# Attention factor b moved from p into the adjacency-weighted features, p as one max from a PSUM row, weight product in quarter steps from tiles loaded first, all orders and banks new

## The chip, the cores and the metric

The kernel runs on the 8 cores of one Trainium2 chip. The batch of 32 is split: each core computes 4 samples (n = 0 to 3) with no traffic between cores. The time is that of the slowest core, in microseconds of the device.

## What is computed

A sample is x of 256 channels by 512 features. The chain has two graph layers, each behind a normalization with relu, and a residual add:

```python
h = relu(layernorm(x))
# layer 0: attention over the 512 features, adj as the output weight
q = einsum('c,bcn->bn', wq, h);  k = einsum('c,bcn->bn', wk, h)
s = q[:, None, :] + k[:, :, None];  s = where(s > 0, s, 0.01 * s)
att = softmax(s, axis=-1)
x = x + relu(einsum('oc,bcm->bom', adj, einsum('bcn,bmn->bcm', h, att)) + bm)
h = relu(layernorm(x))
# layer 1: two kernels over the 256 channels, masked by adj without its diagonal
z_l = h @ W_lang.T;  z_g = h @ W_grav.T;  v = h @ W_V.T
A_l = max(cosine(z_l, z_l), 0);  A_g = exp(-dist2(z_g) / (2 sigma^2))
K = w_l * rownorm(A_l * adj) + (1 - w_l) * rownorm(A_g * adj)
x = x + (K @ v) @ W_O.T
```

All is float32. TensorE runs on fp32r, so each operand is split in a high part (rounded to fp32r) and a low part (the rest), and each product is three matmuls: hi·hi, lo·hi, hi·lo (the helper `three`, L662 to L665).

## The kernel before, in words

Each engine has one program written out by hand, a list of calls in a fixed order; semaphores join them. PE is TensorE, DVE VectorE, ACT ScalarE, POOL GpSimd, SP the engine that issues all DMAs, in order.

**Weight product (once per core).** wov = W_O·W_V is made from W_V (index V, in k_both) and W_O (index O, in x_res[2:4], the place of samples 2 and 3, whose x is loaded only when the low parts of O are made). ACT makes high parts (`weight_high`), POOL the low parts of V (into z_lo) and DVE those of O (into v_lo); `wov_half(d, c)` on PE makes the half c of the sum for block row d, two of four k each; `wov_high` and `wov_low` (ACT, DVE) split the result. Nothing in the attention needs it; v_block needs all of it.

**Layer 0, per sample n.** DVE takes `stats`, `moments` and `norm_terms`, POOL the power in `norm_scale`, ACT `h_make` and `h_high`, POOL or DVE `h_low`. PE: `adj_h(n, j)`, for four blocks j of 128 features, gives adj·h and with two more columns q and k (a bank of 258 columns). DVE copies q and k out (`qk_take`), takes the maximum of q over the row (`q_tops`, a PE transpose `q_row`, `q_maximum`) and the exponents (`arguments`). With a = exp(q-qmax), b = exp(0.01(q-qmax)) per feature of the inner index, and v = exp(-0.99·relu(k+qmax)) per feature of the outer one, the softmax numerator is max(a, b·v). Before, ACT makes a, b, v as columns (`columns`), PE turns v (`v_turn`), DVE spreads it over the partitions by four shuffles (`v_spread`, v_row), and DVE makes p_f for four blocks j (`p_make`, L1070, one multiply and one max, all in SBUF). ACT rounds it to p_hi (`p_high`), p_lo = p_f - p_hi comes from DVE for j = 0 to 2 and from POOL for j = 3 (`p_low`, L959 and L288), and POOL adds the four blocks to p_sum (`p_total`, L306, L310). ACT and DVE also split adj·h into ha_hi and ha_lo (`ha_high`, `ha_low`). PE: `attend(n, o)`, o = 0, 1, is the product over j, 12 matmuls of 512 columns. The sum over partitions is `total` (PE transposes), `z_total` and `z_column` (DVE), and `rz_to_row` (PE) and `rz_rows` (ACT) make it a row; `over_z` (DVE) multiplies by it into y, `relu_bias` (ACT) works on y in SBUF, and `residual` (DVE, L1100) adds y to x_res.

**Layer 1** takes samples in pairs (i = 0, 1): `h2_make`, `h2_transpose`, `ht_high`, `ht_low`; `z_block` (LANG and GRAV, four each) and `v_block` (four), 12 matmuls of 512 columns each; then `gram`, `other_half`, masks and degrees on DVE, `k_transpose`, and `mix` with `output` and a store.

**Orders and banks.** The eight PSUM banks (`bank`, 512 columns each) are given to each result by tables (`ha_bank`, `num_bank` and so on). A call on PE carries, where the bank was used before, one more wait: `adj_h(1, 1, s_ovlo, 1)` waits until DVE has taken wov block 0 out of the bank. High and low parts of p lie in a ring of RING = 6 blocks. Each engine works strictly in the order of its list, so a call that waits holds all calls behind it. `warm` runs transposes that no one reads (41 at the start, 9 ahead of `rz_to_row(1)`).

## Time and profile before

| | us |
|---|---|
| median of 3 runs (185.37 to 185.84) | 185.54 |
| span of the profiled execution, slowest core | 184.0 |
| spans of the 8 cores | 181.7 to 184.0 |

A profile is one execution; its span runs from the first to the last instruction of a core, and the time of the run is measured around it, here 1.5 us more. The page of the profile gives: busy time of each engine (for PE 91% of the span, DVE 74%, ACT 45%, POOL 33%), the same in 40 slices, the DMA queues, the chain of work that ended last, and groups of equal instructions with their mean. In the slices DVE is at 9 tenths or more from about 20 to 70 us and at 5 to 7 behind it; POOL is busy between 14 and 70 us and nearly idle behind it.

### The profile page before, as it was taken

The numbers are of one execution on the slowest core, as the hardware profiler recorded it, in microseconds if no ns is written. First come the engines' busy times: TensorE is split into PE (matmuls) and PEld (weight loads), VectorE is DVE, ScalarE is ACT, GpSimd is POOL, SyncE is SP. The second block draws the span as 40 slices with busy tenths as digits, with TensorE's granted clock in tenths as the row PEclk, the third lists the DMA queues.
The fourth block names the chain that finished last, engine by engine and source line by source line (L and its number), as shares of the span: only waits on it lengthen the run. The fifth ranks groups of instructions, "written<-read, shape, count | busy, mean of one in ns | idle before, by whom it ended". The sixth has DMA issues, their size and how long they took to land.

```text
span 184.0 us, 2770 instructions; the slowest of 8 cores (181.7 to 184.0 us)
## 1 busy us (share of the span) xinstructions
PE 167.7 (91%) x888; PEld 142.3 (77%) x888; DVE 135.6 (74%) x362; ACT 82.2 (45%) x162; POOL 59.9 (33%) x61
## 2 busy tenths in 40 slices
PE   6963997996789499999999999999999999999993
PEld 6953786775669478887888888989888989988883
DVE  1819799999999999898992451664558768787643
ACT  2439485958706735655313115541134651325410
POOL 1219489995928975001930010110000002000000
PEclk9998799998799969999999999999999999999999
DMA  6598693000000000000000000000000001031014
GB/s 136 154 321 300 231 227 119 0 2 0 0 4 2 0 0 2 4 0 0 0 0 4 0 0 0 0 5 0 2 0 4 0 0 57 0 118 59 0 57 171
DMA packets 5614, 9.09 MB, mean 49 GB/s; under 512 B 864, under 2 KB 1632, under 8 KB 5600
## 3 DMA queue, kind: packets, MB, share of 16 engines
q1 hardware_dynamic: 5600, 8.92, 15.6%
q8 instruction: 7, 0.11, 0.2%
q14 instruction: 7, 0.06, 0.1%
HBM read 6.82 MB, written 2.10 MB: 48 GB/s over the span
## 4 chain that ended last, share of the span: by engine, by line
PE 68%; DVE 20%; DMA 5%; issue 4%; SPq 2%; DVEq 0%
PE bank L663 18%; PE bank L665 18%; PE bank L664 17%; DMA x_res<-x_dram 5%; PE bank L773 4%; PE bank L774 4%; DVE p_f L1070 4%; DVE p_lo L959 3%; DVE bn L991 2%; PE bank L786 2%; DVE x_res L1100 2%; PE bank L738 1%; DVE ha_lo L959 1%; DVE v_lo L959 1%; DVE v_row L1061 1%
## 5 line engine op out<-in xcount | busy, mean ns | idle before, releaser
L1111 DVE SCALAR_TENSOR_TENSOR z_lo<-z_hi,bank 128x512 fp32r<-128x512 f32 x16 | 10.6, 682 | 10.9 <-ACT z_hi L475 10.8
L991 DVE BATCH_NORM_STATS2 bn<-x_res 128x6 f32<-128x512 f32 x16 | 10.7, 685 | 7.8 <-DMA x_res<-x_dram 7.7
L475 ACT ACTIVATE z_hi<-bank 128x512 fp32r<-128x512 f32 x16 | 9.1, 598 | 16.0 <-PE bank L665 9.9
L277 POOL TENSOR_TENSOR rstd<-var,minus_half 128x2 f32<-128x2 f32 x7 | 5.1, 729 | 33.6 <-DVE var L1001 33.6
L1070 DVE TENSOR_SCALAR p_f<-v_row,col_b,col_a 128x512 f32<-128x512 f32 x16 | 15.8, 1026 | 0.1
L773 PE MATMUL bank<-z_hi 128*128 128x256 f32 x64 | 15.8, 286 | 0.0
L663 PE MATMUL bank<-wov_hi,ht_hi 128*128 128x512 f32 x32 | 13.5, 423 | 2.4 <-DVE ht_lo L959 2.4
L315 POOL TENSOR_TENSOR r_norm<-sq_lm,minus_half 128x2 f32<-128x2 f32 x4 | 2.7, 692 | 39.7 <-DVE sq_lm L1129 39.7
L774 PE MATMUL bank<-z_hi,z_lo 128*128 128x256 f32 x64 | 15.6, 282 | 0.0
L959 DVE TENSOR_TENSOR p_lo<-p_f,p_hi 128x512 fp32r<-128x512 f32 x12 | 14.2, 1202 | 0.2 <-issue 0.2
L663 PE MATMUL bank<-p_hi,ha_hi 128*128 128x512 f32 x32 | 13.2, 412 | 1.2 <-DVE p_lo L959 1.2
L665 PE MATMUL bank<-wov_hi,ht_lo 128*128 128x512 f32 x32 | 13.2, 412 | 0.0
L663 PE MATMUL bank<-ae_hi,h_hi 128*128 128x258 f32 x32 | 10.5, 327 | 2.9 <-DVE wov_lo L959 1.2
L664 PE MATMUL bank<-wov_lo,ht_hi 128*128 128x512 f32 x32 | 13.1, 409 | 0.0
L663 PE MATMUL bank<-ht_hi,lang_hi 128*128 128x512 f32 x32 | 13.0, 406 | 0.0
L663 PE MATMUL bank<-ht_hi,grav_hi 128*128 128x512 f32 x32 | 12.9, 403 | 0.0
L664 PE MATMUL bank<-ht_lo,grav_hi 128*128 128x512 f32 x32 | 12.6, 395 | 0.0
L665 PE MATMUL bank<-ht_hi,grav_lo 128*128 128x512 f32 x32 | 12.6, 395 | 0.0
L664 PE MATMUL bank<-ht_lo,lang_hi 128*128 128x512 f32 x32 | 12.6, 395 | 0.0
L665 PE MATMUL bank<-ht_hi,lang_lo 128*128 128x512 f32 x32 | 12.6, 395 | 0.0
L665 PE MATMUL bank<-p_hi,ha_lo 128*128 128x512 f32 x32 | 12.6, 393 | 0.0
L664 PE MATMUL bank<-p_lo,ha_hi 128*128 128x512 f32 x32 | 12.5, 391 | 0.0
(146 smaller groups left out, 480.1 us busy)
## 6 DMA issues: line engine op xcount, KB each, us to landing
x_res<-x_dram SPq DMA_DIRECT2D x8, 256.0 KB, 5.0
out_dram<-x_res SPq DMA_DIRECT2D x7, 256.0 KB, 2.1
x_res<-w_o_t_dram SPq DMA_DIRECT2D x2, 512.0 KB, 7.0
k_both<-w_v_dram SPq DMA_DIRECT2D x2, 512.0 KB, 8.8
h<-w_lang_t_dram SPq DMA_DIRECT2D x2, 512.0 KB, 8.0
k_both<-w_grav_t_dram SPq DMA_DIRECT2D x2, 512.0 KB, 6.1
y<-adj_ext_dram SPq DMA_DIRECT2D x1, 258.0 KB, 4.9
adjz<-adj_dram SPq DMA_DIRECT2D x1, 256.0 KB, 8.6
```

Source lines behind the costliest of these rows:

```text
L277: pool.tensor_tensor(rstd[:, layer, n], var[:, layer, n], minus_half[:], ALU.pow).then_inc(s_rstd[layer], 1)
L475: act.activation(z_hi[:, e], z_bank[kind, i, e][:], ACT.Copy, scale=0.5).then_inc(s_zhi[kind], 1)
L663: pe.matmul(o, a_hi, b_hi, start=first, stop=False)
L664: pe.matmul(o, a_hi, b_lo, start=False, stop=False)
L665: return pe.matmul(o, a_lo, b_hi, start=False, stop=last)
L773: pe.matmul(o, z_hi[:, e, m], z_hi[:, e, own], start=e == 0, stop=False)
L774: mm = pe.matmul(o, z_lo[:, e, m], z_hi[:, e, own], start=False, stop=e == NB - 1)
L786: mm = pe.transpose(gt_bank[kind, n][:, t * C + u * 128:t * C + (u + 1) * 128], k_both[:, kind - LANG, n % 2, u, t * 128:(t + 1) * 128], i ...
L959: return dve.tensor_tensor(o, f, hi.bitcast(fp32), ALU.subtract)
L991: dve.bn_stats(bn[:, layer, n, t], x_res[:, n, t]).then_inc(s_bn[layer], 1)
L1070: dve.tensor_scalar(p_f[:, j], v_row[:], col_b[:, n, j:j + 1], col_a[:, n, j:j + 1], ALU.mult, ALU.max).then_inc(s_pf, 1)
L1111: dve.scalar_tensor_tensor(out=z_lo[:, e], in0=z_hi[:, e].bitcast(fp32), scalar=-2.0, in1=z_bank[kind, i, e][:], op0=ALU.mult, op1=ALU.add ...
```

## The change

**Factor b.** a = b·c with c = exp(0.99(q-qmax)), so that max(a, b·v) = b·max(c, v). b now goes into the features: `ha_high` on ACT multiplies by the column b, and `ha_low` on DVE does the same in one scalar_tensor_tensor. What is left of p is max(v, c). `columns` makes c and b (128x4 each) and no v.

**The row of v.** `k_row(n)` on PE turns the four columns k_pos to rows in one bank (4 transposes; `v_turn` was 1). `v_exp(n)` on ACT takes the exponential of it twice: to v_row in SBUF (for POOL) and in place in the bank (for DVE). The four shuffles are gone, and so are the tiles p_f and y.

**p.** `p_high` (4 per sample) moves from ACT to DVE: one max from the bank. `p_low` is one scalar_tensor_tensor from the same bank, all four on DVE. POOL makes the sum from v_row by itself: `p_first` and three `p_add`, that is 4 tensor_scalar with two column operands and 3 adds; before it had 3 adds and one p_lo. The ring has 8 blocks.

**End of layer 0.** `over_z` and `relu_bias` work in the attention's own bank, and `residual` adds bank and x_res.

**Weight product.** W_V and W_O are loaded in four DMAs of 256 KB each, in turn; the first of each goes ahead of x. `wov_part(d, k)` has one k (3 matmuls). The first sample's adjacency product is cut in halves (`adj_half(j, t)`). x of sample 1, adj, LANG, GRAV and the x of samples 2 and 3 follow; the small loads (bm, gate, sigma) come last.

**Orders.** All five lists and all bank tables are new; `warm(9)` is gone, all six `h_low` of samples 1 to 3 are on POOL.

```diff
-    RING = 6
+    RING = 8
...
-            load_x(0, 0)
-            load_x(0, 1)
-            load_ae()
-            load_bm()
-            load_weight(O, 0)
-            load_scalars()
-            load_weight(V, 0)
...
+            def p_first(n):
+                pool.wait_ge(s_vrow, n + 1)
+                pool.wait_ge(s_cols, n + 1)
+                if n:
+                    pool.wait_ge(s_tt, n)
+                pool.tensor_scalar(p_sum[:], v_row[:, n % 2], col_c[:, n, 0:1], col_b[:, n, 0:1], ALU.max, ALU.mult
+                                   ).then_inc(s_part, 1)
...
+            def p_add(n, j):
+                pool.tensor_scalar(p_term[:, j % 2], v_row[:, n % 2], col_c[:, n, j:j + 1], col_b[:, n, j:j + 1],
+                                   ALU.max, ALU.mult).then_inc(s_part, 1)
+                pool.wait_ge(s_part, (2 * NB - 1) * n + 2 * j)
+                pool.tensor_tensor(p_sum[:], p_sum[:], p_term[:, j % 2], ALU.add).then_inc(s_part, 1)
...
-                copy(ha_hi[:, n % 2, j], ha_bank[n, j][:, 0:C]).then_inc(s_hahi, 1)
+                act.wait_ge(s_cols, n + 1)
+                act.activation(ha_hi[:, n % 2, j], ha_bank[n, j][:, 0:C], ACT.Copy, scale=col_b[:, n, j:j + 1]
+                               ).then_inc(s_hahi, 1)
...
+            def v_exp(n):
+                act.wait_ge(s_kr, n + 1)
+                if n >= 2:
+                    act.wait_ge(s_part, (2 * NB - 1) * (n - 1))
+                act.activation(v_row[:, n % 2], kr_bank[n][:], ACT.Exp, scale=SLOPE - 1.0).then_inc(s_vrow, 1)
+                act.activation(kr_bank[n][:], kr_bank[n][:], ACT.Exp, scale=SLOPE - 1.0).then_inc(s_vexp, 1)
...
+            def k_row(n, *free):
+                ready(*free)
+                pe.wait_ge(s_arg, n + 1)
+                pe.wait_ge(s_ident, 2)
+                for j in range(NB):
+                    mm = column_to_row(kr_bank[n][:, j * 128:(j + 1) * 128], k_pos[:, n, j:j + 1])
+                mm.then_inc(s_kr, 1)
...
-                dve.tensor_scalar(p_f[:, j], v_row[:], col_b[:, n, j:j + 1], col_a[:, n, j:j + 1],
-                                  ALU.mult, ALU.max).then_inc(s_pf, 1)
...
+                dve.tensor_scalar(p_hi[:, c % RING], kr_bank[n][:], col_c[:, n, j:j + 1], None, ALU.max
+                                  ).then_inc(s_phi, 1)
...
-                minus_hi(p_lo[:, c % RING], p_f[:, j], p_hi[:, c % RING]).then_inc(s_plo, 1)
+                dve.scalar_tensor_tensor(out=p_lo[:, c % RING], in0=kr_bank[n][:], scalar=col_c[:, n, j:j + 1],
+                                         in1=p_hi[:, c % RING].bitcast(fp32), op0=ALU.max, op1=ALU.subtract
+                                         ).then_inc(s_plo, 1)
...
-                dve.tensor_tensor(x_res[:, n, o], x_res[:, n, o], y[:, o], ALU.add).then_inc(s_x1[o], 1)
+                dve.tensor_tensor(x_res[:, n, o], num_bank[n, o][:], x_res[:, n, o], ALU.add).then_inc(s_x1[o], 1)
```

**DMA queue, start of the program.** Of SP's list before, the loads up to adj; `y` is the place of adj with wq and wk, `k_both` that of W_V, `x_res<-w_o_t_dram` W_O:

```order
L196 DMA x_res<-x_dram 128x512 x2
L199 DMA y<-adj_ext_dram 128x2x258
L202 DMA bm_col<-bm_t_dram 128x2
L215 DMA x_res<-w_o_t_dram 128x2x512
L208 DMA gate<-gate_logit_dram 128x1
L209 DMA sig<-log_sigma_dram 128x1
L215 DMA k_both<-w_v_dram 128x2x512
L196 DMA x_res<-x_dram 128x512
L215 DMA k_both<-w_v_dram 128x2x512
```

The same stretch now:

```order
L213 DMA k_both<-w_v_dram 128x512
L213 DMA x_res<-w_o_t_dram 128x512
L194 DMA x_res<-x_dram 128x512 x2
L197 DMA ae_f<-adj_ext_dram 128x2x258
L213 DMA k_both<-w_v_dram 128x512
L213 DMA x_res<-w_o_t_dram 128x512
L213 DMA k_both<-w_v_dram 128x512
L213 DMA x_res<-w_o_t_dram 128x512
L213 DMA k_both<-w_v_dram 128x512
L213 DMA x_res<-w_o_t_dram 128x512
L194 DMA x_res<-x_dram 128x512 x2
```

Two weight tiles stand ahead of x of sample 0, and the three small loads have left the stretch.

**VectorE, around the maximum of sample 1.** Before, from the last two statistics of layer 0 (x of sample 3) to the first p of sample 1:

```order
L991 BN_STATS bn<-x_res 128x6 x2
L1047 TENSOR_REDUCE q_max<-bank 128x1
L1000 TENSOR_SCALAR nmean<-mv 128x2
L1001 TENSOR_SCALAR var<-mv 128x2
L1052 TENSOR_SCALAR q_less<-qk,q_max 128x4
L1053 TENSOR_SCALAR k_pos<-qk,q_max 128x4
L1083 TENSOR_REDUCE z_sum<-bank 128x4
L996 BN_AGGR mv<-bn 128x2 x2
L959 TENSOR_TENSOR p_lo<-p_f,p_hi 128x512
L1061 STREAM_SHUFFLE v_row<-bank 128x128 x4
```

Now:

```order
L1002 BN_STATS bn<-x_res 128x6 x2
L1046 SCALAR_TENSOR_TENSOR ha_lo<-bank,col_b,ha_hi 128x256
L1042 COPY qk<-bank 128x2
L1007 BN_AGGR mv<-bn 128x2 x2
L1042 COPY qk<-bank 128x2 x2
L1011 TENSOR_SCALAR nmean<-mv 128x2
L1012 TENSOR_SCALAR var<-mv 128x2
L1052 TENSOR_REDUCE q_top<-qk 128x1
L1072 TENSOR_SCALAR p_hi<-bank,col_c 128x512
L1056 TENSOR_REDUCE q_max<-bank 128x1
L1078 SCALAR_TENSOR_TENSOR p_lo<-bank,col_c,p_hi 128x512
L1061 TENSOR_SCALAR q_less<-qk,q_max 128x4
```

The statistics of sample 3 used to stand behind q_top of sample 1 and now stand ahead of it and of the last ha_lo of sample 0.

**GpSimd, samples 1 to 2.** Before, from the low parts of W_lang to the low part of h of sample 3:

```order
L325 TENSOR_TENSOR lang_lo<-h,lang_hi 128x512 x3
L294 TENSOR_TENSOR h_lo<-h,h_hi 128x512
L277 TENSOR_TENSOR rstd<-var,minus_half 128x2
L279 TENSOR_TENSOR nmr<-nmean,rstd 128x2
L288 TENSOR_TENSOR p_lo<-p_f,p_hi 128x512
L306 TENSOR_TENSOR p_sum<-p_f 128x512
L310 TENSOR_TENSOR p_sum<-p_sum,p_f 128x512 x2
L294 TENSOR_TENSOR h_lo<-h,h_hi 128x512
```

Now, up to the last term of sample 1 and the first h_lo of sample 3:

```order
L288 TENSOR_TENSOR h_lo<-h,h_hi 128x512
L301 TENSOR_SCALAR p_term<-v_row,col_c,col_b 128x512
L304 TENSOR_TENSOR p_sum<-p_sum,p_term 128x512
L319 TENSOR_TENSOR lang_lo<-h,lang_hi 128x512
L301 TENSOR_SCALAR p_term<-v_row,col_c,col_b 128x512
L304 TENSOR_TENSOR p_sum<-p_sum,p_term 128x512
L301 TENSOR_SCALAR p_term<-v_row,col_c,col_b 128x512
L304 TENSOR_TENSOR p_sum<-p_sum,p_term 128x512
L288 TENSOR_TENSOR h_lo<-h,h_hi 128x512
```

The p_lo of GpSimd is gone, and before each add stands a product of its own.

## Rows read from the trace of the kernel before

**Rows 1.** The page: span, and busy time of TensorE, VectorE, ScalarE, GpSimd.

```profile
span 184.0 us, 2770 instructions; the slowest of 8 cores (181.7 to 184.0 us)
PE 167.7 (91%) x888; PEld 142.3 (77%) x888; DVE 135.6 (74%) x362; ACT 82.2 (45%) x162; POOL 59.9 (33%) x61
```

**Rows 2.** Waits of TensorE: who waited for whom, us in total, times, longest.

```profile
PE bank L663 <- DVE v_lo L959: 4.5, 1, 4.5
PE bank L663 <- DVE ht_lo L959: 2.4, 1, 2.4
...
PE bank L663 <- DVE p_lo L959: 1.2, 1, 1.2
PE bank L663 <- DVE wov_lo L959: 1.2, 1, 1.2
PE bank L663 <- DVE ha_lo L959: 1.1, 1, 1.1
PE bank L668 <- DVE ha_lo L959: 0.6, 1, 0.6
PE bank L663 <- DVE h_lo L959: 0.5, 1, 0.5
```

**Rows 3.** Stretches: us, busy of PE, PEld, DVE, ACT, POOL, granted clock, DMA share, GB/s.

```profile
10.00:12.00 2.00, 2.00 (x18) 1.93 (x17) 0.00 (x0) 0.00 (x0) 0.00 (x0) 1.00 1.04 386
16.00:20.00 4.00, 3.35 (x10) 2.61 (x11) 3.05 (x13) 2.18 (x7) 3.75 (x5) 0.65 0.87 272
44.00:48.00 4.00, 3.86 (x19) 3.86 (x20) 3.80 (x7) 3.05 (x6) 3.67 (x3) 0.57 0.00 0
64.00:68.00 4.00, 3.67 (x10) 2.92 (x11) 4.00 (x6) 1.64 (x3) 3.69 (x3) 0.62 0.00 0
72.00:180.00 108.00, 108.00 (x581) 91.85 (x581) 72.68 (x213) 41.39 (x79) 12.13 (x14) 1.00 0.04 13
```

**Rows 4.** Timeline of TensorE: start us, us, what, idle time before it and its releaser.

```profile
8.78 0.36 PE L663 MATMUL bank<-ae_hi,h_hi 128*128 128x258 f32 x1
...
57.56 0.65 PE L668 MATMUL bank<-ident,z_inv 128*128 128x128 f32 x4
57.97 0.37 PE L663 MATMUL bank<-ae_hi,h_hi 128*128 128x258 f32 x1
...
64.33 0.47 PE L663 MATMUL bank<-wov_hi,ht_hi 128*128 128x512 f32 x1 [2.39 <-DVE ht_lo L959]
...
69.21 0.39 PE L665 MATMUL bank<-wov_hi,ht_lo 128*128 128x512 f32 x1
69.44 0.39 PE L663 MATMUL bank<-wov_hi,ht_hi 128*128 128x512 f32 x1
```

**Rows 5.** VectorE by form: count, busy us, mean ns, idle before.

```profile
L1070 DVE TENSOR_SCALAR p_f<-v_row,col_b,col_a 128x512 f32<-128x512 f32 x16 | 15.8, 1026 | 0.1
L959 DVE TENSOR_TENSOR p_lo<-p_f,p_hi 128x512 fp32r<-128x512 f32 x12 | 14.2, 1202 | 0.2 <-issue 0.2
...
L1100 DVE TENSOR_TENSOR x_res<-x_res,y 128x512 f32<-128x512 f32 x8 | 8.7, 1092 | 1.7 <-ACT y L440 1.7
...
L1218 DVE TENSOR_TENSOR x_res<-bank,x_res 128x512 f32<-128x512 f32 x7 | 4.8, 691 | 3.0 <-PE bank L665 2.9
...
L1061 DVE STREAM_SHUFFLE v_row<-bank 128x128 f32<-128x128 f32 x16 | 3.8, 302 | 0.0
```

**Rows 6.** GpSimd by form.

```profile
L310 POOL TENSOR_TENSOR p_sum<-p_sum,p_f 128x512 f32<-128x512 f32 x8 | 11.3, 1415 | 1.1
...
L325 POOL TENSOR_TENSOR lang_lo<-h,lang_hi 128x512 fp32r<-128x512 f32 x4 | 5.1, 1290 | 0.0
...
L320 POOL TENSOR_SCALAR_AFFINE_SELECT adjz<-adjz 128x512 f32<-128x512 f32 x1 | 0.6, 627 | 0.0
```

**Rows 7.** Timeline of VectorE: the first two statistics.

```profile
3.40 0.69 DVE L991 BATCH_NORM_STATS2 bn<-x_res 128x6 f32<-128x512 f32 x1 [3.40 <-DMA x_res<-x_dram]
4.42 0.69 DVE L991 BATCH_NORM_STATS2 bn<-x_res 128x6 f32<-128x512 f32 x1 [0.33 <-DMA x_res<-x_dram]
```

More of the change, by code:

```diff
@@ L871, in _ @@
-            attend(1, 1, s_rz, 1)
-            total(1, s_qmax, 3)
-            v_turn(2, s_ovlo, 3)
-            warm(9, bank[6], s_halo, 11)
-            rz_to_row(1)
-            adj_h(3, 0, s_zsum, 2)
-            adj_h(3, 1, s_vrow, 3)
-            h2_transpose(0, 0, s_rz, 2)
-            h2_transpose(0, 1, s_halo, 12)
-            adj_h(3, 2, s_ovlo, 4)
-            adj_h(3, 3, s_halo, 10)
-            v_block(0, 0, s_htlo, 1)
-            v_block(0, 1, s_yn, 4)
-            total(2, s_yn, 3)
@@ new lines, in _ @@
+            wov_part(0, 2)
+            wov_part(2, 2)
+            wov_part(0, 3)
+            wov_part(1, 2)
+            wov_part(1, 3)
+            wov_part(3, 0, s_halo, 3)
+            wov_part(3, 1)
+            adj_h(1, 0, s_ovlo, 1)
+            adj_h(1, 1, s_ovlo, 2)
+            adj_h(1, 2, s_halo, 2)
+            adj_h(1, 3, s_halo, 1)
+            wov_part(3, 2)
+            q_row(1, s_halo, 4)
+            wov_part(2, 3)
+            total(0, s_qmax, 2)
+            wov_part(3, 3)
@@ new lines, in _ @@
+            k_row(1, s_plo, 4)
+            attend(0, 0, s_zsum, 1)
+            rz_to_row(0, s_halo, 7)
+            attend(0, 1, s_halo, 6)
+            adj_h(2, 0, s_ovlo, 4)
+            adj_h(2, 1, s_ovlo, 3)
+            adj_h(2, 2, s_rz, 1)
+            adj_h(2, 3, s_halo, 8)
+            attend(1, 0, s_halo, 5)
+            q_row(2, s_x1[1], 1)
+            total(1, s_plo, 8)
+            k_row(2, s_qmax, 3)
+            attend(1, 1, s_x1[0], 1)
+            rz_to_row(1, s_halo, 11)
+            adj_h(3, 0, s_halo, 10)
@@ new lines, in _ @@
+            h2_transpose(0, 0, s_halo, 12)
+            adj_h(3, 1, s_halo, 9)
+            adj_h(3, 2, s_rz, 2)
+            adj_h(3, 3, s_zsum, 2)
+            h2_transpose(0, 1, s_htlo, 1)
+            v_block(0, 0, s_x1[0], 2)
+            v_block(0, 1, s_htlo, 2)
+            q_row(3, s_vlo, 1)
+            attend(2, 0, s_x1[1], 2)
+            k_row(3, s_qmax, 4)
+            h2_transpose(1, 0, s_vlo, 2)
+            h2_transpose(1, 1, s_plo, 12)
+            attend(2, 1, s_halo, 13)
+            z_block(LANG, 0, 0, s_halo, 14)
@@ L1276, in _ @@
+            qk_take(1, 1)
+            moments(0, 3)
+            qk_take(1, 2)
+            qk_take(1, 3)
+            add_eps(0, 3)
+            q_tops(1)
+            p_high(0, 3)
             q_maximum(1)
-            norm_terms(0, 2)
+            p_low(0, 3)
             arguments(1)
             z_total(0)
-            moments(0, 3)
-            p_low(0, 2)
-            v_spread(1)
+            gate_math()
             z_column(0)
@@ L1335, in _ @@
+            p_low(2, 0)
+            p_high(2, 3)
             moments(1, 1)
-            norm_terms(1, 1)
+            v_low(0, 0)
+            add_eps(1, 1)
             p_low(2, 1)
             p_low(2, 2)
+            p_low(2, 3)
+            q_maximum(3)
+            arguments(3)
+            v_low(0, 1)
+            ha_low(3, 0)
+            ht_low(1, 0)
+            ht_low(1, 1)
+            ha_low(3, 1)
+            ha_low(3, 2)
+            z_low(0, LANG, 0)
             z_total(2)
             z_column(2)
-            v_low(0, 0)
@@ L1353, in _ @@
             over_z(2, 0)
             over_z(2, 1)
-            q_maximum(3)
+            z_total(3)
+            p_low(3, 1)
             residual(2, 0)
+            z_column(3)
+            lang_diagonal(0)
+            p_low(3, 2)
+            p_low(3, 3)
             stats(1, 2, 0)
-            arguments(3)
+            ha_low(3, 3)
+            over_z(3, 0)
             residual(2, 1)
             stats(1, 2, 1)
+            over_z(3, 1)
+            z_low(0, GRAV, 0)
+            residual(3, 0)
```

814 lines of the change are left out of this document (368 added, 446 removed).

## The prediction

> **What bounds the kernel now.** I read the page first. TensorE is busy for 167.7 of 184.0 us, and no other engine for more than 135.6 [rows 1]. So the end moves only if TensorE has less to do, waits less, or runs at the higher clock for longer. The waits of TensorE come next: seven that matter, 11.5 us together (4.5 + 2.4 + 1.2 + 1.2 + 1.1 + 0.6 + 0.5), all released by VectorE [rows 2]. The stretches show the third item. After such waits the granted clock stands at 0.65, 0.57 and 0.62 of the full one for four microseconds, that is partly at 1.2 instead of 2.4 GHz; from 72 to 180 us it is 1.00 and TensorE has no idle time at all [rows 3]. The three low stretches cost 4 x (1 - 0.65) = 1.4, 1.7 and 1.5 us.
>
> The last wait of all ends at 64.33 us, where v_block(0, 0) begins [rows 4]. I call this the anchor. Behind it the kernel before is a solid row of matmuls, and the change takes none out of it. Ahead of it, 64.33 - 8.78 = 55.6 us pass from the first real matmul [rows 4], of which 11.5 are waits and 3.1 clock. The remaining 41.0 still hold the short restarts behind each wait. Counted the other way: 96 matmuls of 258 columns at half of 0.23 us, 96 of 512 at 0.23, and some 48 transposes at 0.1 (four of them from 57.56 to 57.97) are 38 [rows 4]. The work ahead of the anchor is thus 38 to 41; I take 39.4. warm(9) falls away and three k_row for three v_turn come in (9 more transposes), so it stays the same.
>
> **What VectorE gets back.** Per sample, before: 4 p_f at 1.03, 3 p_lo at 1.20, 2 residuals at 1.09 and 4 shuffles at 0.30 = 11.1 us [rows 5]. Now: 4 p_high, 4 p_low and 2 residuals, all with one operand from a bank. The nearest row for such an operation is the add of a bank and x_res at 0.69 [rows 5], so 10 x 0.69 = 6.9. That frees 4.2 us per sample, and two and a half samples lie ahead of the anchor: about 10 us on the engine that releases every wait. ScalarE loses four p_hi and gains two exponentials per sample; it is busy 45% of the span [rows 1], and I cost this at nothing, hidden behind VectorE's list. If ScalarE is late, it is at h_make(2), which now stands behind four high parts of weights.
>
> The rows say that p from a bank is cheaper than p from SBUF: 0.69 against 1.03 and 1.20 [rows 5]. The Trainium skill has a rule that speaks against this ("VectorE: DVE Perf Modes", Why PSUM operands drop a tier): a fp32 operation on one SBUF tensor can run at two results a cycle, any PSUM operand puts it back to one. By that rule p_high would be dearer than p_f was, and the change would free less. It holds for an operation alone; here p_f had GpSimd beside it and its mean is 1.03, so the trace does not bear the loss out.
>
> **What GpSimd gets.** Before: 3 adds and one p_lo per sample; now 3 adds and 4 one-input products. The price of such a product is in no row. From below it is the one-input affine_select on 128x512, 0.63; from above the add with two tensor inputs, 1.42 [rows 6]. A product reads one tensor, so it is nearer the first: I take 0.8. Two-input operations I take at 1.3, the calm value of lang_lo [rows 6], since VectorE hardly has operations with two SBUF inputs any more. The skill's "GPSIMD Engine Reference", section 3.1, gives 769 ns for 512 elements with one input and a higher price per element with two; by it the sum is 0.1 us lower, and no row here shows it.
>
> **The path up to the anchor,** walked by the new lists.
> - *Start.* x of sample 0 now stands behind two weight tiles. At the best rate shown, 386 GB/s, 0.5 MB take 1.3 us [rows 3]; at the distance of the two x tiles, 3.40 to 4.42, they take 2.0 [rows 7]. I take 1.3. The second half of h_lo adds a wait of 0.4, behind a weight_low.
> - *Weight product.* All tiles of V and O are there early and the low parts keep pace, so the wait of 4.5 goes whole. With it goes the first fall of the clock. adj_h(1, 0) asks for wov_low(0), which VectorE reaches about 0.5 late.
> - *q_row(1).* It asks for q_tops(1), and that now stands behind the statistics of sample 3 on VectorE. That x is issued last, behind 1.5 MB (x of sample 2 and GRAV), and all of it is held until the low parts of O are made, at about 17 us. 2 MB at 272 to 386 GB/s [rows 3] are 5.4 to 7.7; with 2 to the first landing (an estimate from the first x tile, there 3.4 us after the start [rows 7]) x is there at 25 to 27. Two statistics at 0.69 [rows 7] and some small operations later q_tops is ready, about 28.5. TensorE arrives at 27.1: 8.8 + 1.3 + 0.4 + 0.5 + 16.1 of work (two adjacency products, 14 parts, transposes). Wait 1.4, and 0.7 more until q_maximum behind a p_high. I take 2.1 (0.7 to 3.5).
> - *GpSimd.* From var of sample 3 (about 29.5) it has until h_low(3, 1) 11 two-input operations, 4 products and two norm_scale: 14.3 + 3.2 + 2.2 = 19.7, so it is done at 49.2. TensorE would be at adj_h(3, 0) at about 48.4. Two waits of 0.8, one at total(1), one here: 1.6.
>
> Anchor: 8.8 + 1.3 + 39.4 + 0.4 + 0.5 + 2.1 + 1.6 = 54.1. Waits of 2.1 in one place fell together with a low clock before (2.4 at the anchor, 0.5 and 1.1 close together before 44.6), so one fall of 1.7 stays: 55.8, which is 8.5 earlier.
>
> **Behind the anchor.** The low stretch at 64 goes (1.5). k_row(3) costs 0.3 more than v_turn. The order here is new as well, with two samples' p sums on GpSimd late (total(2) about 6 us after GpSimd is done with it). VectorE is busy only 73 of 108 us and GpSimd 12 before [rows 3], so there is room, but a walk does not see every bank; I charge 1.0 for waits.
>
> **Sum:** 8.5 + 1.5 - 0.3 - 1.0 = 8.7 us. The profiled span of 184.0 becomes 175.3; the median lies 1.5 above the span, so 176.8.
>
> **Rivals.**
> A. *As summed,* 174.5 to 179. Chance 0.58.
> B. *Less than that is left to wait.* x of sample 3 comes early (1.4), no fall of the clock (1.7), no waits behind the anchor (1.0): 176.8 - 4.1 = 172.7, with the lower count of work 171.3. Chance 0.13.
> C. *GpSimd takes VectorE's place.* At the two-input price for products and adds, the 4 products and 11 operations of its last stretch cost 2.6 and 1.3 more: 180.7. For it: from 14 to 70 us it is busy already, and it now has all h_low. Against: one tensor is read where the row of 1.42 reads two. Chance 0.11.
> D. *A new wait in the back half.* One like that of rows 2 (2.4) with a fall of the clock (1.5), less the 1.0 allowed: 179.7. Against: 108 us without a gap before. Chance 0.08.
> E. *Slower.* The two-column form of tensor_scalar is dear on GpSimd. Each us above 0.8 delays the sums of sample 0 by four, of which 2.3 are covered, and the last stretch by four. The gain is gone where 8d - 2.3 = 8.7, at a product of 2.2 us; at 3.0 the time would be 192. For it: the trace has no such instruction. Against: the dearest 128x512 group shown is 1.42. Chance 0.06.
> F. *It does not do what it says.* If an operation on a bank cost the 1.1 of those on SBUF, VectorE would still be the bound: 10 x 1.1 = 11 per sample, as before, and only the wait of 4.5 with its fall of the clock would go, against 1.3 at the start and as much in new waits: 182 to 185.8. Against: every bank row is near 0.69. Chance 0.04.
>
> **Numbers.** A measurement of this kernel can tell about 0.3% from no change, 0.6 us. Faster is A to D and most of F, 0.92; same 0.02; slower E and a little of F, 0.06. The range takes in A to D with the bounds of the start and of x: 171.8 to 181.5.
>
> **What would show it.** In the page after: TensorE busy near 165, VectorE near 120. Its waits ahead of v_block(0, 0) should be some 5 us, v_block(0, 0) should begin at 54 to 57, the tensor_scalar of GpSimd be near 0.8, p_high and p_low near 0.69. The q_row of sample 1 should wait for VectorE, and this for a DMA of x. The prediction is wrong if GpSimd's products are above 1.4, if x of sample 0 comes over 2 us later, or if TensorE waits over 2 us in all behind v_block(0, 0).

## The result, and the profile after

| | before | changed |
|---|---|---|
| time, median us (lowest to highest) | 185.69 (185.37 to 187.01), 4 runs | 190.60 (190.43 to 191.32), 4 runs |
| span of the profiled execution, us | 184.0 | 188.9 |

The ratio is 1.0269, with an interval from 1.0228 to 1.0310. The change makes the kernel 5 us slower. The forecast was 176.8 us, in a range of 171.8 to 181.5: it was wrong by 13.8 us, and in its sign. Now and then one die runs at a lower granted clock and the execution takes some per cent longer; the ratios here leave such runs out.

The page of the changed kernel, first its span and its busy times (these answer to [rows 1]), then GpSimd's share in 40 slices and the granted clock, and the chain of work that ended last:

```profile
span 188.9 us, 2725 instructions; the slowest of 8 cores (186.9 to 188.9 us)
PE 168.5 (89%) x891; PEld 143.1 (76%) x891; DVE 119.9 (63%) x331; ACT 78.2 (41%) x150; POOL 83.5 (44%) x74
...
POOL 2347999989999609995991000530000020000000
PEclk9978999889966999999996999999999999999999
...
PE 64%; POOL 25%; DMA 4%; issue 2%; DVE 2%; SPq 1%; ACT 0%; POOLq 0%
```

VectorE fell from 135.6 to 119.9 us, as was forecast. GpSimd rose from 59.9 to 83.5 us. That is still under half of the span, yet a quarter of the chain now runs over it, because its work is not spread: from the fifth to the thirteenth slice (19 to 61 us) it hardly pauses, and again, with one pause of 2 us, from the sixteenth to the twenty-first (71 to 99 us). The groups by form tell what fills it (they answer to [rows 5, 6]):

```profile
L301 POOL TENSOR_SCALAR p_term<-v_row,col_c,col_b 128x512 f32<-128x512 f32 x12 | 24.9, 2074 | 0.0
L304 POOL TENSOR_TENSOR p_sum<-p_sum,p_term 128x512 f32<-128x512 f32 x12 | 15.4, 1282 | 1.0
L296 POOL TENSOR_SCALAR p_sum<-v_row,col_c,col_b 128x512 f32<-128x512 f32 x4 | 8.3, 2076 | 2.7 <-PE bank L726 2.0 <-ACT v_row L431 0.7
L1072 DVE TENSOR_SCALAR p_hi<-bank,col_c 128x512 fp32r<-128x512 f32 x16 | 11.6, 743 | 0.8 <-ACT bank L432 0.8
L1078 DVE SCALAR_TENSOR_TENSOR p_lo<-bank,col_c,p_hi 128x512 fp32r<-128x512 f32 x16 | 11.5, 742 | 0.0
```

One product (max with a column, then times a column) takes 2.07 us on GpSimd, where the prediction put 0.8. It is dearer than the add of two tensors (1.28 here; its 1.42 of before was taken as the upper bound). The two operations of VectorE on a bank take 0.74.

The waits of TensorE, which answer to [rows 2]: line, releaser, us in total, times, longest.

```profile
PE bank L726 <- POOL p_sum L304: 9.3, 3, 5.1
PE bank L655 <- DVE h_lo L1031: 3.4, 1, 3.4
PE bank L660 <- DVE ha_lo L1046: 2.0, 1, 2.0
```

The wait of 4.5 for the weight product is gone. New are 3.4 for the first h_lo and 9.3, in three pieces, for the sum of terms. The timeline of TensorE (start, duration, what, idle time before it and its releaser) has, in order of time, the first adjacency product, q_row(1), total(1), v_block(0, 0) and total(3); it answers to [rows 4].

```profile
11.50 0.36 PE L655 MATMUL bank<-ae_hi,h_hi 128*128 128x258 f32 x1 [3.40 <-DVE h_lo L1031]
...
33.63 0.29 PE L660 MATMUL bank<-ident,q_top 128*128 128x128 f32 x1 [1.96 <-DVE ha_lo L1046]
...
56.23 1.09 PE L726 MATMUL bank<-ident,p_sum 128*128 128x128 f32 x4 [5.13 <-POOL p_sum L304]
...
65.75 0.48 PE L655 MATMUL bank<-wov_hi,ht_hi 128*128 128x512 f32 x1
...
100.10 0.63 PE L726 MATMUL bank<-ident,p_sum 128*128 128x128 f32 x4 [2.84 <-POOL p_sum L304]
```

v_block(0, 0), the anchor, begins 1.4 us later than before, and behind it the changed kernel needs 188.9 - 65.75 = 123.2 us, where the kernel before needs 184.0 - 64.33 = 119.7. The stretches (columns as in [rows 3]) show what a wait for the sum does to the clock:

```profile
52.00:56.00 4.00, 0.00 (x0) 0.00 (x0) 1.94 (x7) 1.51 (x5) 3.92 (x3) 0.64 0.00 0
56.00:60.00 4.00, 3.77 (x13) 3.41 (x14) 2.62 (x7) 1.79 (x4) 3.92 (x6) 0.51 0.00 0
96.00:100.00 4.00, 1.26 (x11) 1.06 (x9) 1.30 (x2) 1.01 (x2) 3.88 (x3) 1.00 0.00 0
100.00:104.00 4.00, 3.90 (x13) 3.21 (x14) 1.35 (x2) 0.00 (x0) 0.00 (x0) 0.61 0.02 6
108.00:184.00 76.00, 76.00 (x415) 64.71 (x414) 50.69 (x164) 28.30 (x53) 5.30 (x9) 1.00 0.04 16
```

From 52 to 56 us TensorE does nothing and GpSimd is busy for 3.92 of the 4 us. In the four behind it TensorE works at 0.51 of the full clock, that is nearly all of it at the lower level. The same follows the wait at 97 us, at 0.61. Finally GpSimd's own timeline, for the end of sample 1:

```profile
52.67 2.07 POOL L301 TENSOR_SCALAR p_term<-v_row,col_c,col_b 128x512 f32<-128x512 f32 x1
54.82 1.26 POOL L304 TENSOR_TENSOR p_sum<-p_sum,p_term 128x512 f32<-128x512 f32 x1
```

The term before these stands at 49.26 and its add at 51.43: nothing lies between them, and total(1) starts when the last add ends.

### The profile page after: what moved, and what is told of

It is laid out like the page before. It is cut to its first block, busy times and chain, and to the rows that moved or that the text cites. A ratio compares the mean times of both kernels' runs of the same rounds, so it can differ in the third digit from the quotient of the medians.

```text
span 188.9 us, 2725 instructions; the slowest of 8 cores (186.9 to 188.9 us)
## 1 busy us (share of the span) xinstructions
PE 168.5 (89%) x891; PEld 143.1 (76%) x891; DVE 119.9 (63%) x331; ACT 78.2 (41%) x150; POOL 83.5 (44%) x74
## 4 chain that ended last, share of the span: by engine, by line
PE 64%; POOL 25%; DMA 4%; issue 2%; DVE 2%; SPq 1%; ACT 0%; POOLq 0%
PE bank L655 17%; PE bank L657 17%; PE bank L656 17%; POOL p_term L301 10%; POOL p_sum L304 5%; DMA ae_f<-adj_ext_dram 4%; POOL p_sum L296 3%; PE bank L775 3%; PE bank L776 3%; POOL h_lo L288 3%; PE bank L740 2%; PE bank L788 2%; PE bank L660 2%; POOL rstd L279 2%; POOL lang_lo L319 2%
## 5 line engine op out<-in xcount | busy, mean ns | idle before, releaser
L301 POOL TENSOR_SCALAR p_term<-v_row,col_c,col_b 128x512 f32<-128x512 f32 x12 | 24.9, 2074 | 0.0
L479 ACT ACTIVATE z_hi<-bank 128x512 fp32r<-128x512 f32 x16 | 9.6, 602 | 36.8 <-PE bank L657 29.7
L279 POOL TENSOR_TENSOR rstd<-var,minus_half 128x2 f32<-128x2 f32 x7 | 5.9, 844 | 27.4 <-DVE var L1012 27.4
L1002 DVE BATCH_NORM_STATS2 bn<-x_res 128x6 f32<-128x512 f32 x16 | 10.9, 687 | 10.1 <-DMA x_res<-x_dram 10.0
L1112 DVE SCALAR_TENSOR_TENSOR z_lo<-z_hi,bank 128x512 fp32r<-128x512 f32 x16 | 10.7, 680 | 10.1 <-ACT z_hi L479 10.1
L304 POOL TENSOR_TENSOR p_sum<-p_sum,p_term 128x512 f32<-128x512 f32 x12 | 15.4, 1282 | 1.0
L655 PE MATMUL bank<-p_hi,ha_hi 128*128 128x512 f32 x32 | 13.8, 432 | 0.0
L655 PE MATMUL bank<-ht_hi,grav_hi 128*128 128x512 f32 x32 | 13.5, 421 | 0.0
L657 PE MATMUL bank<-ht_hi,grav_lo 128*128 128x512 f32 x32 | 13.3, 417 | 0.0
L656 PE MATMUL bank<-ht_lo,grav_hi 128*128 128x512 f32 x32 | 13.3, 414 | 0.0
L655 PE MATMUL bank<-wov_hi,ht_hi 128*128 128x512 f32 x32 | 13.0, 405 | 0.0
L657 PE MATMUL bank<-p_hi,ha_lo 128*128 128x512 f32 x32 | 12.8, 399 | 0.0
L657 PE MATMUL bank<-wov_hi,ht_lo 128*128 128x512 f32 x32 | 12.6, 395 | 0.0
```

The costliest lines, as they stand in the source:

```text
L279: pool.tensor_tensor(rstd[:, layer, n], var[:, layer, n], minus_half[:], ALU.pow).then_inc(s_rstd[layer], 1)
L301: pool.tensor_scalar(p_term[:, j % 2], v_row[:, n % 2], col_c[:, n, j:j + 1], col_b[:, n, j:j + 1], ALU.max, ALU.mult).then_inc(s_part, 1)
L304: pool.tensor_tensor(p_sum[:], p_sum[:], p_term[:, j % 2], ALU.add).then_inc(s_part, 1)
L479: act.activation(z_hi[:, e], z_bank[kind, i, e][:], ACT.Copy, scale=0.5).then_inc(s_zhi[kind], 1)
L655: pe.matmul(o, a_hi, b_hi, start=first, stop=False)
L656: pe.matmul(o, a_hi, b_lo, start=False, stop=False)
```

## The experiments

The theory after the result (G): the length of GpSimd's list, stretched by the price of the product, sets the times of total(1) and total(3). Its rivals: the later x tiles, the new load on VectorE, the new order itself. The ratio is always to the kernel before, run on the same chip.

### The terms left out

```diff
-            p_add(n, 1); p_add(n, 2); p_add(n, 3)      # in short: these calls of all four samples
```

> The changed kernel with terms 1 to 3 of the sum left out (GpSimd makes one product and no add per sample, so the softmax sum is incomplete); nothing else moves. This is what the change is worth with GpSimd out of the way. Theory G: 176 to 179 us. Rival D: at most 2 us less than 190.6, so 188.5 or more.

Measured: 178.64 us, ratio 0.960 (0.953 to 0.966). The waits of TensorE for the sum are gone:

```profile
PE bank L636 <- DVE h_lo L1012: 3.4, 1, 3.4
PE bank L636 <- DVE ha_lo L1027: 1.9, 1, 1.9
```

Three products and three adds a sample on GpSimd cost 12 us, with the rest of the change in place. So all of the loss hangs on them. The rest is a gain of 7 us; that is an upper end for the change as a whole, since this kernel leaves most of the softmax sum out, while the forecast gain of 8.7 had the sum in it.

### The terms on VectorE

The main lines of the edit, with arguments shortened to `[..]` here and below:

```diff
-                pool.tensor_scalar(p_term[:, j % 2], v_row[:, n % 2], col_c[..], col_b[..], ALU.max, ALU.mult)
+                dve.tensor_scalar(p_term[:, j], kr_bank[n][:], col_c[..], col_b[..], ALU.max, ALU.mult)
```

> The changed kernel, but VectorE makes the four terms b*max(v, c) from the PSUM row (16 more operations there, about 0.74 us each as p_high measured), and GpSimd keeps only the three adds of 1.28 us per sample; the copy of v in SBUF is left out. Theory G (the two-column product at 2.07 us on GpSimd made it the bound): the three waits of TensorE for p_sum (9.3 us) and most of the clock falls behind them (about 4 us) go, so 177 to 180 us. Rival D (the later loads of x bound the front, the waits for p_sum only stand where another wait would): 188 to 190 us. Rival V (VectorE is back as the bound with 12 us more): 183 to 187 us.

Measured: 186.42 us, ratio 1.003 (0.999 to 1.006). The wait for the sum falls from 9.3 to 2.0 us, but VectorE pays for it with 12.8 us:

```profile
L1066 DVE TENSOR_SCALAR p_term<-bank,col_c,col_b 128x512 f32<-128x512 f32 x16 | 12.8, 800 | 0.0
```

So 4 us come back, as the rival with VectorE as the bound had it (183 to 187), and not the 10 or more of theory G. The same operation is 2.6 times as fast on VectorE, yet VectorE is itself close to the path: against the kernel without the terms the time is 7.8 us longer.

### The loads of x

The first kernel issues the two x tiles of sample 0 ahead of the two weight tiles (and makes their parts in that order), the second the x tiles of sample 3 ahead of GRAV, the third does both with the terms left out.

```diff
-            load_weight(V, 0)
-            load_weight(O, 0)
             load_x(0, 0)
             load_x(0, 1)
             load_ae()
+            load_weight(V, 0)
+            load_weight(O, 0)
```

> The changed kernel with x of sample 0 and adj ahead of the first two weight tiles in the DMA queue again (and the two high and low parts of weights moved behind it on ScalarE, GpSimd and VectorE). The first adjacency matmul started at 11.50 us against 8.78 before. Theory D: the whole chain starts 2.7 us earlier and the clock fall at 12 to 16 us (1.7) goes: 186 to 188 us. Theory G: GpSimd's chain starts when the exponents of sample 0 are there, so it moves by what they move, 1.5 to 2.5 us, with no gain from the clock: 188 to 189 us. If the weight tiles, now later, hold up the product: 190.6.

> The changed kernel with x of sample 3 ahead of both GRAV loads in the DMA queue. VectorE stood 2.2 us waiting for it at 31.2 us and q_row of sample 1 was 2.0 us late on TensorE. Theory D: 1.5 to 3 us less, 187.5 to 189. Theory G: GpSimd has work without a gap from 18 to 64 us, so the total of sample 0 and 1 come no earlier and nothing changes: 190.0 to 190.8 us.

> The kernel with terms 1 to 3 of the sum left out (178.6 us), and now x of sample 0 first and x of sample 3 ahead of GRAV. With GpSimd out of the way the loads should be the bound of the front. Theory D: the start is 1 to 3 us earlier and q_row of sample 1 comes 2 us earlier: 174.5 to 177 us. Rival: other waits stand behind, 178 to 179.

Measured: 191.69 us (ratio 1.029, 1.023 to 1.035), 191.33 us (1.026, 1.020 to 1.032) and, without the terms, 177.58 us (0.954, 0.951 to 0.956). With x first the sum is waited for 10.4 us instead of 9.3:

```profile
PE bank L726 <- POOL p_sum L304: 10.4, 3, 5.3
PE bank L655 <- DVE h_lo L1031: 2.7, 1, 2.7
```

With GpSimd's list as it is, neither order changes the time: both ratios are the 1.027 of the changed kernel within their intervals. Theory G had expected 188 to 189 for the first of them, and that missed too. Where GpSimd is free the medians say 178.64 - 177.58 = 1.1 us for the early loads, but they are from two chips and the intervals of their ratios overlap. The loads are not the cause of the loss.

### The terms on ScalarE

b times max(v, c) is a + max(bv - a, 0), and so one activation; the sum of the a is put back in the first add, which VectorE makes.

```diff
+                act.activation(p_term[:, j % 3], v_row[:], ACT.Relu, scale=col_b[..], bias=less_a[..])
```

> The changed kernel with the terms of the sum on ScalarE: b*max(v, c) = relu(b*v - a) + a, one activation of 128x512 per block (16, about 0.65 us each), the sum of a added on VectorE in the first add (4 operations), two adds per sample left on GpSimd (1.28 each instead of 12.1 us of work per sample). Theory G (GpSimd's products were the bound, the rest of the change is sound): 180 to 183 us, between the 178.6 without the terms and 185.6 before. Rival A (ScalarE, 45% busy, becomes the bound where its list stands behind loads): 184 to 187.

Measured: 190.95 us, ratio 1.027 (1.023 to 1.031). I had expected a gain, and there is none, though GpSimd falls to 45.5 us. The waits have spread:

```profile
PE bank L732 <- POOL p_sum L296: 3.8, 1, 3.8
PE bank L661 <- DVE ha_lo L1052: 3.1, 1, 3.1
...
PE bank L746 <- ACT h L446: 2.0, 1, 2.0
```

ScalarE is busy for less than half of the span here too, but its list is in order. term(0, 3) waits 3.4 us for the first add on VectorE, and the high parts of the weights stand behind it. TensorE also waits 2.0 us for an h that ScalarE makes late. Low use of an engine alone says nothing of room in its order.

### The same products in the kernel before

> One part alone, on the kernel before: GpSimd no longer sums the p_f of VectorE but makes its own four products per sample from v_row with two columns (mult, max) and adds them; all else as before. 16 products of 2.07 us more on GpSimd. Theory G: GpSimd was 90% busy up to 70 us, so most of two and a half samples' 8.3 us shows: 195 to 203 us. Rival H (it hides, as VectorE is the bound there): 185 to 188 us.

```diff
+                    pool.tensor_scalar(p_term[:, 0], v_row[:], col_b[..], col_a[..], ALU.mult, ALU.max)
```

Measured: 215.08 us, ratio 1.157 (1.151 to 1.163), well above what was expected. TensorE waits 27.3 us for the sum, in all four samples:

```profile
PE bank L728 <- POOL p_sum L314: 27.3, 4, 7.2
```

This part alone, 36.8 us of products on GpSimd, costs 29 us in the old order. In the changed kernel the later terms, 24.9 + 15.4 = 40.3 us of products and adds, cost 12. The new order seems to hide more, but this pair of runs does not show it by itself: in the old kernel v_row has one place, so that VectorE can write the next row only when GpSimd has read the last one. That the new order is not what costs is shown by the run at the prediction's price, below.

### The price of each form

Seven forms, each twice, at the end of GpSimd's list, where TensorE's long row of matmuls runs and GpSimd has nothing else.

> The changed kernel with 14 more operations of 128x512 at the very end of GpSimd's list, two each of seven forms on v_row, where GpSimd is idle: max and mult with two columns; max with one column; max and mult with two constants; max with one constant; mult with one column; mult and add with two columns; add of two tensors. The time of the kernel stays within 1 us of 190.6. If the price lies in the column operands, the constant forms cost 0.6 to 0.8 us; if it lies in the number of arithmetic steps, the one-step forms cost about half of 2.07; if in max, the mult and add form is cheap; if in the kind of instruction, all tensor_scalar forms cost about 2.

The one run took 193.26 us, 2.7 more than 190.6, where at most 1 was expected: the added work was not free. The groups, with the mean in ns behind the busy time:

```profile
L375 POOL TENSOR_SCALAR p_term<-v_row,col_c,col_b 128x512 f32<-128x512 f32 x2 | 4.1, 2072 | 0.1
L377 POOL TENSOR_SCALAR p_term<-v_row 128x512 f32<-128x512 f32 x2 | 3.8, 1923 | 0.2
L379 POOL TENSOR_SCALAR p_term<-v_row,col_b 128x512 f32<-128x512 f32 x2 | 3.1, 1568 | 0.2
L376 POOL TENSOR_SCALAR p_term<-v_row,col_c 128x512 f32<-128x512 f32 x2 | 3.1, 1562 | 0.2
L378 POOL TENSOR_SCALAR p_term<-v_row 128x512 f32<-128x512 f32 x2 | 3.0, 1490 | 0.2
L381 POOL TENSOR_TENSOR p_term<-v_row 128x512 f32<-128x512 f32 x2 | 2.6, 1290 | 0.2
L380 POOL TENSOR_SCALAR p_term<-v_row,col_c,col_b 128x512 f32<-128x512 f32 x2 | 1.5, 766 | 0.2
```

L375 is max and mult with two columns, the kernel's own: 2.07 us, the same as in the crowded first 66 us. VectorE works here too, so no row shows the operation quite alone; but all seven forms ran in the same surroundings, and their prices differ by the form. L377 has two constants instead (1.92), L378 max with one constant (1.49), L376 max with one column (1.56), L379 mult with one column (1.57). One column instead of a constant costs 0.07, two cost 0.15, a second step behind max 0.4 to 0.5. L380 falls out: mult and add with two columns takes 0.77, little over a third of max and mult, and half of one step alone.

### The changed kernel at the price of the prediction

That form allows the run that tests the prediction directly: the same instructions on the same tiles, at the price I had put down. The sums are then of other terms.

```diff
-                                   ALU.max, ALU.mult).then_inc(s_part, 1)
+                                   ALU.mult, ALU.add).then_inc(s_part, 1)
```

> The changed kernel with the sixteen GpSimd operations as they stand, on the same tiles with the same two columns, but with the steps mult and add instead of max and mult (so the sums are of the wrong terms, and the output is not the reference's). At the end of GpSimd's list that form took 0.82 us against 2.1 us. Theory P (the price of the product on GpSimd is the step of the prediction that failed, and the rest of its sum holds but for 1 to 3 us): 16 x 1.25 = 20 us less on GpSimd, which ends its first stretch near 48 us instead of 64.5 us; waits for the sum under 2 us; 178.5 to 180.5 us, next to the 178.6 us without the later terms. Theory S (the cheap form was cheap only on an idle core, and beside the other engines' work it costs near 2 us too): 188 us or more, and the mean of the operation tells it. Theory R (the prediction would have missed by more than its range even at its own price): 182 us or more with the operation at 0.8 us.

Measured: 182.06 us, ratio 0.976 (0.968 to 0.983). GpSimd and the wait for the sum:

```profile
L301 POOL TENSOR_SCALAR p_term<-v_row,col_c,col_b 128x512 f32<-128x512 f32 x12 | 9.3, 777 | 0.0
```

```profile
PE bank L655 <- DVE h_lo L1031: 4.6, 1, 4.6
PE bank L660 <- issue: 3.1, 2, 1.8
PE bank L660 <- DVE ha_lo L1046: 2.3, 1, 2.3
...
PE bank L726 <- POOL p_sum L304: 0.6, 1, 0.6
```

The price of the product alone is 190.6 - 182.1 = 8.5 us of the miss of 13.8; by the ratios to each chip's kernel before it is (1.027 - 0.976) x 185.7 = 9.5. At its own price the prediction would have had the right sign. Whether it would have stayed in its range is open: the median lies 0.6 above 181.5, the ratio makes 181.2, with an interval of 179.8 to 182.5. Theory P had expected 178.5 to 180.5, so more was left over than it allowed. The timeline gives the points from which the other 5 us are read, and one stretch the clock:

```profile
12.84 0.55 PE L655 MATMUL bank<-ae_hi,h_hi 128*128 128x258 f32 x1 [4.57 <-DVE h_lo L1031]
...
34.25 0.30 PE L660 MATMUL bank<-ident,q_top 128*128 128x128 f32 x1 [2.34 <-DVE ha_lo L1046]
...
62.32 0.48 PE L655 MATMUL bank<-wov_hi,ht_hi 128*128 128x512 f32 x1
...
52.00:56.00 4.00, 2.62 (x9) 2.26 (x10) 3.93 (x11) 2.57 (x8) 2.67 (x5) 0.68 0.00 0
```

### The work split between two engines

VectorE makes the first two terms of each sample (or, in the third kernel, the first), GpSimd the others and the adds. The second and third also have the early loads of x.

```diff
+                dve.tensor_scalar(p_sum[:] if j == 0 else p_term[:, 0], kr_bank[n][:], col_c[..], col_b[..],
+                                  ALU.max, ALU.mult).then_inc(s_pt, 1)
```

> Work split in half: VectorE makes terms 0 and 1 of each sample from the bank row (8 operations that took 0.80 us in the run with all sixteen terms there), GpSimd terms 2 and 3 (2.07 us each) and the three adds (1.28 us each). GpSimd then has 8.0 us a sample instead of 12.1 us, 16.6 us less in all, and its first stretch without a gap ends near 48 us instead of 64.5 us. Theory G (the length of GpSimd's list set the end of the changed kernel; each microsecond put on VectorE costs about 0.6 us, as the 7.8 us between all terms on VectorE and no terms at all, over 12.8 us of added VectorE work, say): 178.6 us without the terms, plus 0.6 x 6.4 = 3.9 us: 182 to 183 us, waits of TensorE for the sum of terms under 2 us. Theory V (VectorE is as tight as GpSimd, so that what is moved comes back one for one): 185 to 187 us. Theory O (the new order itself costs, whoever makes the terms): 186 us or more.

> As the split in half, and the blocks of x of the first sample load before the first two weights, those of the fourth before the third pair of weights. Without the terms this DMA order was worth 1.1 us (178.6 to 177.6 us), with all terms on GpSimd nothing. Theory G: with GpSimd off the bound it is worth about 1 us again: 181 to 182 us. Theory V or O: no gain over the split in half, 185 us or more. A time under 182.5 us beats the kernel before by over 1.5%.

> VectorE makes term 0 of each sample alone (4 operations of 0.80 us), GpSimd the other three and the adds: 10.1 us a sample on GpSimd, 8.3 us less in all before the products of the fourth sample; loads in the order with x first. Theory G: GpSimd's stretch ends near 56 us, the 5.1 us wait for the second sample's sum falls under 2 us and the last one under 1 us; 177.6 us plus 0.6 x 3.2 = 1.9 us plus 2 to 4 us of waits left: 181.5 to 184 us. Theory V: 183 to 185 us. Theory O: 187 us or more.

Measured: 183.01 us (0.983, 0.975 to 0.990), 182.68 us (0.983, 0.975 to 0.992), 184.55 us (0.992, 0.987 to 0.997). With two terms each no wait for the sum is left; with one on VectorE 6.5 us are:

```profile
PE bank L724 <- POOL p_sum L302: 6.5, 3, 3.2
```

All three beat both kernels, the third by less than 1%. Theory G met the first at its edge and was 0.7 and 0.6 us too low for the others. In the third it also had the wait for the second sample's sum under 2 us, and it is 3.2; 184.55 is as much the number of the rival with VectorE (183 to 185). The early x is worth 0.3 us here, which the intervals cannot tell from nothing.

### The sum from the cheap form

Max has been taken already in p_hi, so GpSimd only needs p_hi times b, and a column of zeros makes that the cheap form. The sum is then of the high parts, and the row of exponentials for GpSimd is not needed.

```diff
-                act.activation(v_row[:, n % 2], kr_bank[n][:], ACT.Exp, scale=SLOPE - 1.0)
-                pool.tensor_scalar(p_term[:, j % 2], v_row[:, n % 2], col_c[..], col_b[..], ALU.max, ALU.mult)
+                pool.tensor_scalar(p_term[:, j % 2], p_hi[:, c % RING].bitcast(fp32), col_b[..], zero_col[:],
+                                   ALU.mult, ALU.add)
```

> GpSimd makes each term from p_hi, which VectorE has in SBUF anyway, as p_hi times b plus a column of zeros (mult, add: 0.78 us in the last run); p_sum is so made of the high parts of p alone, whose rounding is small in a sum over 512 keys. ScalarE's four extra exponentials and the tile v_row fall away. Theory L (what is left of the miss is VectorE's list and the loads of x up to the q_row of sample 1): 181.5 to 182.5 us, as with the cheap form on v_row (182.1 us), q_row(1) at 33 to 34 us. Theory K (part of it was the row of exponentials on ScalarE, for which GpSimd's terms of sample 1 stood 2.25 us): 180 to 181 us. Rival: GpSimd now waits for p_high instead, and gives it back: 183 to 185 us.

> The same with the x tiles of the first and the fourth sample issued earlier. That order was worth 1.1 us without the later terms and 0.3 us with the work split in half. Theory L: q_row(1) still at 32 to 34 us, 0.3 to 1.1 us less than without the early x: 181 us. If the loads alone held the 5 us: 178 us or less. Below 182 us it is the fastest correct version of all runs.

Measured: a ratio of 0.979 (0.968 to 0.990), which is 182 us, and one of 0.972 (0.966 to 0.977); the second is 181.06 us and the fastest version that computes the whole result, 9.5 us under the changed kernel and 4.9 under the one before. Two runs of the first, 181.25 and 183.56 us, lie too far apart to tell it from the run at the prediction's price (0.976), so whether the row of exponentials cost anything stays open. In the second the x tiles bring the first product to 8.51 us, but q_row(0) waits, and q_row(1) still starts at 32.02. In order of time: the first product, the statistics of x of sample 1 on VectorE, q_row(0) and q_row(1).

```profile
8.51 0.36 PE L656 MATMUL bank<-ae_hi,h_hi 128*128 128x258 f32 x1 [0.56 <-DVE h_lo L1032]
...
15.24 0.69 DVE L1003 BATCH_NORM_STATS2 bn<-x_res 128x6 f32<-128x512 f32 x1 [2.74 <-DMA x_res<-x_dram]
...
16.24 0.48 PE L661 MATMUL bank<-ident,q_top 128*128 128x128 f32 x1 [3.92 <-DVE q_top L1053]
...
32.02 0.29 PE L661 MATMUL bank<-ident,q_top 128*128 128x128 f32 x1 [0.33 <-issue]
```

So the head start is lost again at once. On VectorE q_tops(0) stands behind the first statistics of sample 1, whose x is issued behind all eight weight tiles. In the changed kernel that DMA has landed by then; with x of sample 0 first, q_row(0) waits 1.3 to 3.9 us for q_top in all five such runs. A kernel with the x of sample 1 earlier, or q_tops(0) ahead of these statistics, was not run, so what early loads are worth without this wait is not shown.

## Why the prediction was wrong

**The step that failed: "I take 0.8" for a product on GpSimd.** It measured 2.07, and the bound from above, 1.42, was no bound: the argument that an operation reading one tensor is nearer to another one that does than to one reading two did not hold. The steps decide: max and mult is the dearest form tried, mult and add the cheapest, on the same tile and columns. The Trainium skill ("GPSIMD Engine Reference", section 3.1) gives 769 ns for 512 elements as its best case, of a tight loop. The run with mult and add is at 777 ns, near that figure, and the changed kernel with max and mult at 2,074. I had used a best case as a middle value. All three signs of being wrong that the prediction named came: a product above 1.4 (2.07), x of sample 0 over 2 us later (3.4), and waits over 2 us behind v_block(0, 0) (2.84). TensorE's waits ahead of v_block(0, 0) are about 13 us, where some 5 were forecast.

**Rival E was the right mechanism, with too low a chance and too high a threshold.** It had GpSimd's product dear, and the gain gone at 2.2 us. Its sum was near: at 2.07 it gives 8 x 1.27 - 2.3 = 7.9 us of delay, and 8.5 were measured, or 6.6 for each us of product between 0.78 us (182.1) and 2.07 us (190.6). But it was added to a forecast that was itself 5 us too low, so the gain was gone earlier. By a straight line between the two, the time before (185.7) is reached at 0.78 + 3.6 / 6.6 = 1.3 us. That line is an estimate. A price that no row showed, with 16 uses and TensorE waiting for three of the four sums, deserved more than 0.06.

**The start: wrong in size.** The forecast had the first product at 10.1 us; it came at 11.50, and at 12.84 on the profiled core at the low price. The first x was ready for its statistics at 6.80, not 3.40 + 1.3 = 4.7:

```profile
6.80 0.69 DVE L1002 BATCH_NORM_STATS2 bn<-x_res 128x6 f32<-128x512 f32 x1 [6.80 <-DMA x_res<-x_dram]
```

The tiles were priced at the best rate shown, 386 GB/s, and the 3.4 us come to about 150 GB/s for the 0.5 MB (an estimate from these rows). Only about half of the lateness reaches q_row(1): first products at 8.51, 11.50 and 12.84 us go with q_row(1) at 32.02, 33.63 and 34.25, in three kernels that differ in more than this.

**q_row(1): the right cause, too small.** It waited for VectorE and this for the DMA of x of sample 3, as said. The statistics came at 31.22, not at 25 to 27:

```profile
31.22 1.36 DVE L1002 BATCH_NORM_STATS2 bn<-x_res 128x6 f32<-128x512 f32 x2 [2.23 <-DMA x_res<-x_dram]
```

q_row(1) was put at about 29.2 and started at 33.63. Issuing this x earlier did not bring it forward: without the terms the statistics then began at 31.33 with no wait for a DMA, and q_row(1) at 33.64, since the low parts of the weights and of p stand ahead of them on VectorE, which had waited 1.72 us for ScalarE at its first p_high. That list I had not walked.

**The 5 us that are left at the prediction's own price,** step by step, from the run with mult and add: start 12.84 - 10.1 = 2.7; from there to q_row(1) 21.4 instead of 19.1, 2.3; from q_row(1) to the anchor 28.1 instead of 26.6, 1.5; behind the anchor 118.4 instead of 119.5, -1.1. The sum is 5.4, the difference of the spans 180.7 and 175.3. The parts are a book of where the time stands and no proof of causes: the second holds a fall of the clock of 1.7 and the third another (below), and an earlier start gave back only a part of its own length. What each would be worth if mended stays open.

**GpSimd's stretch.** Forecast were the stretch's end at 49.2 and two waits of 0.8. It ended at 60.7 (last h_lo), and total(1) waited 5.13 and total(0) 1.36. Of these 11.5 us, 4.0 are var of sample 3, ready at 33.5 instead of 29.5, 2.4 are GpSimd coming to it late from the products of sample 0, and 5.1 are four products at 1.27 too much. At 0.78 total(1) waited 0.6, near the forecast, but the end came forward only to 56.7: the stretch began at 34.2 and held two idle times of 2.25 and 1.25 us (for v_row and for a var). So most of this step's error, and nearly all of TensorE's wait, was the price; behind it stood the late x of sample 3 and the waits that the products had hidden.

**The clock.** One fall of 1.7 was forecast. The changed kernel has three ahead of the anchor, at 0.57 from 12 and from 36 us and at 0.51 from 56 on (from 52 to 56, at 0.64, TensorE stands still), and one behind it, at 0.61. The run with mult and add has 0.57 from 12, 0.68 from 52 and 0.89 from 56 on, at most 1.7 + 1.3 + 0.4 = 3.4 us. So the fall at 36, the one behind the anchor and a part of the one at 56 go with the price. The first does not: it was to go with the wait for the weight product, and now follows the wait for the first h_lo (3.40, and 4.57 at the low price).

**Behind the anchor** no wait over 2 us was allowed for. One of 2.84 at total(3), with 4 x (1 - 0.61) = 1.6 of clock, makes 4.4 of the 4.8 us by which the changed kernel is longer here than at the low price (123.2 against 118.4). At the low price there is no wait at all there, and the forecast holds within 1.1 us. The room that the prediction saw there is a mean: the page before has VectorE at 8 or 9 tenths up to 97 us, and not at 5 to 7 behind 70.

**VectorE: the size was right, and the reason can be read more closely.** The operations on a bank take 0.74 against 0.69 taken, p_f with 1.03 and p_lo with 1.20 are gone, and the engine is busy 119.9 us, "near 120". The weight product's wait of 4.5 went whole. Both were sound, and 178.64 us without the later terms shows that they are worth having. The prediction set aside a rule of the Trainium skill ("VectorE: DVE Perf Modes", Why PSUM operands drop a tier), by which an fp32 operation on one SBUF tensor can run at two results a cycle, and one with a PSUM operand only at one. The kernel before has a p_f beside which GpSimd is idle (from 85.0 to 87.4 us):

```profile
85.75 0.55 DVE L1070 TENSOR_SCALAR p_f<-v_row,col_b,col_a 128x512 f32<-128x512 f32 x1
```

With 0.55 us it is quicker than any p_high from the bank (0.72 to 0.75 in all 16), and than the same two steps from a bank (0.80), so the traces agree with the rule. But the 16 p_f take from 0.53 to 1.53 us and 1.03 in the mean, the long ones beside GpSimd's reads, while p_high keeps its price with GpSimd busy at its side. What the bank bought is thus not a cheaper operation but one that did not grow longer beside GpSimd. GpSimd's own adds fell as well, from 1.42 to 1.28.

**Two slips in the working** change nothing: in C the four products cost 4 x (1.42 - 0.8) = 2.5 more and not 2.6, and the range from 171.8 does not take in all of B, which goes down to 171.3.
